# Graph-net kernel, second layer: row stores moved from GpSimd to SyncE, eight of sixteen block loads on ScalarE, half the bias added by a matrix product

**Profiler page.** One profiled execution on the slowest core, in us unless ns is written; L12 is line 12 of the kernel. 1 busy time (PEld: TensorE's weight loads), 2 busy tenths in 40 slices (PEclk: granted clock), 3 DMA queues, 4 the chain that ended last, 5 costly groups with the idle time before them and its releaser, 6 DMA issues. The chain is left out here.

```text
span 1839.7 us, 21047 instructions
## 1 busy us (share of the span) xinstructions
PE 1059.5 (58%) x4207; PEld 853.2 (46%) x4207; DVE 1367.7 (74%) x2252; ACT 666.7 (36%) x1430; POOL 1199.6 (65%) x1301
## 2 busy tenths in 40 slices
PE   0111557667666776676667666622566666666663
PEld 0010335445444554454445544521566666666663
DVE  9468666776677667766776677654799999999897
ACT  0000135555555555555555555420122222222222
POOL 0002677777777777777777777617777777777750
PEclk9999997665665656666655666565555555555555
DMA  5564456445544554455445544533677777777773
GB/s 111 159 260 175 160 152 207 137 142 153 165 136 141 156 164 136 141 158 162 136 142 159 160 139 144 182 108 73 164 192 203 195 189 194 199 195 193 189 177 94
DMA packets 226118, 296.38 MB, mean 161 GB/s; under 512 B 146667, under 2 KB 146963, under 8 KB 225772
## 3 DMA queue, kind: packets, MB, share of 16 engines
q1 hardware_dynamic: 118847, 174.20, 30.3%
q0 software_dynamic: 42336, 54.31, 13.8%
q10 hardware_dynamic: 64788, 66.40, 11.0%
HBM read 157.73 MB, written 137.01 MB: 160 GB/s over the span
## 5 line engine op out<-in xcount | busy, mean ns | idle before, releaser
L655 POOL DMA_INDIRECT ring<-edge_pairs,pair_idx x392 | 377.8, 964 | 176.3 <-issue 117.9
L655 POOL DMA_INDIRECT ring<-xw_table,dst_idx x392 | 373.1, 952 | 156.9 <-issue 115.0
L659 POOL DMA_INDIRECT delta_table<-ring,row_idx x392 | 384.7, 981 | 131.6 <-issue 114.2
L1046 PE MATMUL wide<-feats,w 96*128 96x512 f32 x196 | 192.0, 1081 | 267.7 <-DVE feats L1344 267.7
L787 ACT ACTIVATE wide<-pair_tile,xneg 128x64 f32<-128x64 f32 x720 | 178.3, 299 | 211.5 <-DVE xneg L1359 205.7
L1111 PE MATMUL wide<-pair_tile 128*128 128x64 f32 x800 | 177.2, 423 | 118.3 <-DVE pair_tile L1547 118.3
L1111 PEld LDWEIGHTS wide<-pair_tile 128*128 128x128 f32 x800 | 172.5, 332 | 124.0 <-DVE pair_tile L1547 124.0
L1111 PE MATMUL feat_banks<-pair_tile 128*128 128x64 f32 x768 | 170.1, 423 | 103.2 <-DVE pair_tile L1547 103.2
L1053 PEld LDWEIGHTS p_rows<-w,hidden_ring 128*128 128x128 f32 x784 | 193.0, 330 | 50.6 <-issue 50.6
L1111 PEld LDWEIGHTS feat_banks<-pair_tile 128*128 128x128 f32 x768 | 165.6, 332 | 107.7 <-DVE pair_tile L1547 107.7
L1046 PEld LDWEIGHTS wide<-feats,w 96*128 96x128 f32 x196 | 46.0, 292 | 352.9 <-DVE feats L1344 352.9
(11 more groups left out here) (251 smaller groups left out, 1709.6 us busy)
## 6 DMA issues: line engine op xcount, KB each, us to landing
delta_table<-c_tile SPq DMA_DIRECT2D x49, 512.0 KB, 2.7
pair_tile<-delta_table SPq DMA_DIRECT2D x49, 512.0 KB, 5.7
x_table<-pair_tile ACTq DMA_DIRECT2D x49, 512.0 KB, 4.6
pair_tile<-x_table SPq DMA_DIRECT2D x49, 512.0 KB
pair_tile<-in_x SPq DMA_DIRECT2D x48, 512.0 KB, 4.5
xw_table<-pair_tile SPq DMA_DIRECT2D x44, 512.0 KB, 2.8
pair_tile<-edge_rows SPq DMA_DIRECT2D x441, 32.5 KB
edge_rows<-ring POOLq DMA_DIRECT2D x49, 260.0 KB
```

Source lines behind the costliest of these rows:

```text
L655: pool.indirect_dma_start(out=target, out_offset=None, in_=table, in_offset=bass.IndirectOffsetOnAxis(ap=at, axis=0)).then_inc(ready, 16)
L659: pool.indirect_dma_start(out=table, in_=source, in_offset=None, out_offset=bass.IndirectOffsetOnAxis(ap=at, axis=0)).then_inc(ready, 16)
L1046: pe.matmul(hid_p, w1[:], feats[n][:], start=True, stop=True).then_inc(hid_psum, 1)
```

**Old kernel.**

| What | Value |
|---|---|
| Time, median of 3 runs | 1853.14 us (1844.37 to 1854.11) |
| The profiled execution: its time, its span | 1841.47 us, 1839.7 us |
| Busy over the span: DVE, POOL, PE, ACT | 74%, 65%, 58%, 36% |
| Layer 1, 1400 to 1600 us: DVE, POOL, PE, ACT busy | 182.20, 155.43, 128.11, 47.00 us of 200.00 |
| DMA share in that stretch | 0.73, at 194 GB/s |
| One gather on GpSimd (L655), idle ahead of the next | 0.94 us, 0.30 us |
| One ScalarE copy of 128x512 in the sort (L751) | 0.60 us |
| POOL in layer 0, 170 to 1200 us: instructions, busy | 791, 769.82 us of 1030.00 |

**Reference program.**

```python
def layer0(x, edge_index, edge_attr):            # edge_index = (src, dst)
    row = edge_index[0]
    s = segment_sum(edge_attr, row); m = segment_max(edge_attr, row); c = counts
    h = concatenate([s, where(c > 0, m, 0), s / maximum(c, 1), u[batch]], axis=1)
    return relu(h @ W1 + b1) @ W2 + b2
def layer1(x, edge_index):
    row, col = edge_index
    return relu(segment_sum(x[col], row) @ W.T + b)
x = layernorm(x + layer0(x, edge_index, edge_attr_32))
x = layernorm(x + layer1(x, edge_index))         # x: 100000 x 64, float32
```

**Modification.** SyncE now stores a step's gathered rows (`l1_keep`), and in the same slot loads eight blocks (8 to 15) of the tile two steps back, then the residual of the tile before that one. A flag (`behind`) moves a tile's loads behind all stores if its windows need later rows. ScalarE loads blocks 0 to 7, and waits for fewer stored steps (`need_low`, from block 7). For the lower half of a tile, one product of a row of ones with the bias row opens the PSUM bank, the sums accumulate onto it, and ScalarE takes relu straight from PSUM; the upper half keeps its bias on VectorE. Outside layer 1: six edge groups instead of four are gathered ahead at the start of layer 0; in the sort ScalarE copies only the half of the turned keys that is read from two places, and VectorE reads the other half from PSUM; in the leftover tiles of layer 0 two register loads come earlier and a wait for a store comes later. Declarations and unchanged lines are left out.

```diff
 AHEAD = 4
-AT_ONCE = 2
+EARLY = 6
 STEPS = GROUPS // PER
...
 ROWS = GROUPS * COLS
-SP_WINDOWS = 9
-BATCH = 3
+SP_WINDOWS = 8
+BATCH = 4
+SOON = 2
+SLOT = 2
 ACT_WINDOWS = TROWS - SP_WINDOWS
...
+        def upper_of(keys, dist):
+            return keys.rearrange("p (a t d) -> p a t d", t=2, d=dist)[:, :, 1, :]
         def planned(tile):
...
+            done = sp.value_load(plan[0:1, PLAN:PLAN + 1], min_val=0, max_val=STEPS - 2)
+            left = sp.value_load(plan[0:1, PLAN + 1:PLAN + 2], min_val=1, max_val=STEPS - 1)
             sp.wait_ge(y_ready, 2 * (TURNED - 1))
...
             sp.wait_ge(y_ready, 2 * TURNED)
-            done = sp.value_load(plan[0:1, PLAN:PLAN + 1], min_val=0, max_val=STEPS - 2)
-            left = sp.value_load(plan[0:1, PLAN + 1:PLAN + 2], min_val=1, max_val=STEPS - 1)
             with sp.Fori(0, left) as i:
...
-            sp.wait_ge(need_ready, 1)
-            for t in range(STEPS):
+            def l1_keep(s):
+                sp.wait_ge(l1_gathered[s % RN], 16 * STEP_CHUNKS * (s // RN + 1))
+                sp.wait_ge(coded, s + 1)
+                if s >= 1:
+                    sp.wait_ge(rows_out, 16 * s)
+                sp.dma_start(edge_rows[s * STEP_ROWS:(s + 1) * STEP_ROWS, :].rearrange("(n p t) w -> p n (t w)", n=PER, p=P),
+                             near[s % RN].rearrange("p n t w -> p n (t w)")).then_inc(rows_out, 16)
+            def l1_x1(t):
+                if t >= 2:
+                    sp.wait_ge(z_ready, t - 1)
+                sp.dma_start(x1_in[t % 2], x1_table[tile_rows(t), :].rearrange("(p c) f -> p c f", p=P)).then_inc(x1_back[t % 2], 16)
+            def l1_loads(t):
                 if t >= 2:
                     sp.wait_ge(g_psum, 2 * (t - 1))
-                stored = sp.value_load(need[0:1, t:t + 1], min_val=16, max_val=16 * STEPS)
-                sp.wait_ge(rows_out, stored)
-                sp.sem_inc(sp_stands, 1)
-                for first in range(0, SP_WINDOWS, BATCH):
+                for first in range(ACT_WINDOWS, TROWS, BATCH):
                     firsts = [first_row(sp, t, c) for c in range(first, first + BATCH)]
...
                         sp.dma_start(win[t % 2][:, first + k, :], edge_rows[bass.ds(row, P), :]).then_inc(win_in[t % 2], 16)
-                if t >= 2:
-                    sp.wait_ge(z_ready, t - 1)
-                sp.dma_start(x1_in[t % 2], x1_table[tile_rows(t), :].rearrange("(p c) f -> p c f", p=P)).then_inc(x1_back[t % 2], 16)
-                if t == 2:
+                if t >= 1:
+                    l1_x1(t - 1)
+            sp.wait_ge(need_ready, 2)
+            for s in range(STEPS):
+                l1_keep(s)
+                t = s - SLOT
+                if t >= 0:
+                    later = sp.value_load(behind[0:1, t:t + 1], min_val=0, max_val=1)
+                    with sp.If(later < 1):
+                        l1_loads(t)
+                    with sp.Else():
+                        sp.sem_inc(sp_stands, 1)
+                if s == SOON:
                     sp.wait_ge(counted, 1)
                     sp.dma_start(block_rows[:, 1].unsqueeze(0), before_b, allow_slow_non_contiguous=True).then_inc(before_out, 16)
+            sp.wait_ge(rows_out, 16 * STEPS)
+            for t in range(STEPS):
+                later = sp.value_load(behind[0:1, t:t + 1], min_val=0, max_val=1)
+                with sp.If(later > 0):
+                    l1_loads(t)
+                with sp.Else():
+                    sp.sem_inc(sp_stands, 1)
+            l1_x1(STEPS - 1)
...
             pool.wait_ge(idx_kept, 1)
-            for g in range(AHEAD):
+            for g in range(EARLY):
                 l0_gather(g)
...
                         pool.wait_ge(c0_out[n], 16 * C0_PAIRS)
-                if g + AHEAD < GROUPS:
+                if EARLY <= g + AHEAD < GROUPS:
                     l0_gather(g + AHEAD)
...
-            def l1_keep(s):
-                pool.wait_ge(l1_gathered[s % RN], 16 * STEP_CHUNKS * (s // RN + 1))
-                pool.wait_ge(coded, s + 1)
-                if s >= 1:
-                    pool.wait_ge(rows_out, 16 * s)
-                pool.dma_start(edge_rows[s * STEP_ROWS:(s + 1) * STEP_ROWS, :].rearrange("(n p t) w -> p n (t w)", n=PER, p=P),
-                               near[s % RN].rearrange("p n t w -> p n (t w)")).then_inc(rows_out, 16)
             for s in range(STEPS):
                 l1_gather(s)
-                if s < AT_ONCE:
-                    l1_keep(s)
-                elif s > AT_ONCE:
-                    l1_keep(s - 1)
-            l1_keep(STEPS - 1)
...
                 to = KT[0] if n % 2 == 0 else K[0]
-                act.activation(to[:], p_turn[n % 2], ACT.Copy).then_inc(untangled, 1)
+                d = 2 ** (ROW_LEVELS - 1) if n % 2 else 2 ** (n // 2)
+                act.activation(upper_of(to[:], d), upper_of(p_turn[n % 2], d), ACT.Copy).then_inc(untangled, 1)
...
             act.wait_ge(plan_ready, 1)
+            done = act.value_load(plan[0:1, PLAN:PLAN + 1], min_val=0, max_val=STEPS - 2)
+            left = act.value_load(plan[0:1, PLAN + 1:PLAN + 2], min_val=1, max_val=STEPS - 1)
             for s in range(FIRST, PLAN):
...
-            done = act.value_load(plan[0:1, PLAN:PLAN + 1], min_val=0, max_val=STEPS - 2)
-            left = act.value_load(plan[0:1, PLAN + 1:PLAN + 2], min_val=1, max_val=STEPS - 1)
             turns_keep(TURNED - 1)
...
                     act.wait_ge(g_psum, 2 * (t - 1))
-                stored = act.value_load(need[0:1, t:t + 1], min_val=16, max_val=16 * STEPS)
+                stored = act.value_load(need_low[0:1, t:t + 1], min_val=16, max_val=16 * STEPS)
                 act.wait_ge(rows_out, stored)
...
             def windows(t, first, last):
-                for c in range(SP_WINDOWS + first, SP_WINDOWS + last):
+                for c in range(first, last):
                     row = first_row(act, t, c)
...
                 rows = slice(h * HALF_ROWS, (h + 1) * HALF_ROWS)
-                act.wait_ge(gz_ready, 2 * t + h + 1)
+                if h == 0:
+                    act.wait_ge(g_psum, 2 * t + 1)
+                else:
+                    act.wait_ge(gz_ready, t + 1)
                 if t >= 1:
                     act.wait_ge(z_ready, t)
-                act.activation(gr_p[:, rows, :], gz[:, rows, :], ACT.Relu).then_inc(gr_ready, 1)
+                from_ = gz if h else gp[t % 2]
+                act.activation(gr_p[:, rows, :], from_[:, rows, :], ACT.Relu).then_inc(gr_ready, 1)
...
                 if t + 2 < STEPS:
-                    windows(t + 2, 4, 5)
+                    windows(t + 2, 4, 6)
                 l1_relu(t, 1)
                 if t + 2 < STEPS:
-                    windows(t + 2, 5, ACT_WINDOWS)
+                    windows(t + 2, 6, ACT_WINDOWS)
                 if t >= 1:
...
                 pe.wait_ge(hot_ready, 2 * t + h + 1)
-                if t >= 2:
-                    pe.wait_ge(gz_ready, 2 * (t - 2) + h + 1)
+                if t >= 2 and h == 0:
+                    pe.wait_ge(gr_ready, 2 * (t - 2) + 1)
+                elif t >= 2:
+                    pe.wait_ge(gz_ready, t - 1)
+                if h == 0:
+                    pe.matmul(gp[t % 2][:, 0:HALF_ROWS, :].rearrange("p c f -> p (c f)"), ones_row[:], b_row[:],
+                              start=True, stop=False)
                 for c in range(h * HALF_ROWS, (h + 1) * HALF_ROWS):
-                    ins = pe.matmul(gp[t % 2][:, c, :], hot[t % 2][:, c, :], win[t % 2][:, c, 0:FEAT], start=True, stop=True)
+                    ins = pe.matmul(gp[t % 2][:, c, :], hot[t % 2][:, c, :], win[t % 2][:, c, 0:FEAT], start=h == 1,
+                                    stop=h == 1 or c == HALF_ROWS - 1)
                 ins.then_inc(g_psum, 1)
...
-            def exchange(bufs, cur, dist, mirrored=False, ends_phase=None):
+            def exchange(bufs, cur, dist, mirrored=False, ends_phase=None, lower_keys=None):
...
                 left, right = a[:, :, 0, :], a[:, :, 1, :]
+                if lower_keys is not None:
+                    left = lower_keys.rearrange("p (a t d) -> p a t d", t=2, d=dist)[:, :, 0, :]
                 back = slice(None, None, -1) if mirrored and dist > 1 else slice(None)
...
                 dve.wait_ge(w_turned, 1)
+                mark(dve.tensor_copy(b_row[:].rearrange("a (c f) -> a c f", f=FEAT),
+                                     b_b[0:1, :].unsqueeze(1).broadcast_to([1, HALF_ROWS, FEAT])))
                 link(dve.memset(w_two[:], 0.0))
...
                 for d in range(m, -1, -1):
-                    cur = exchange(KT, cur, 2 ** d, ends_phase=turn_ready if d == 0 else None)
+                    cur = exchange(KT, cur, 2 ** d, ends_phase=turn_ready if d == 0 else None,
+                                   lower_keys=p_turn[0] if d == m else None)
                 dve.wait_ge(untangled, 2 * m + 2)
...
                 for d in range(ROW_LEVELS - 1, -1, -1):
```

(34 more changed lines are left out.)

**Outcome.** The edit cost 2.6% of the run time.

The changed kernel takes 1900.77 us (median of 4, 1899.16 to 1902.03) against 1852.86 us (median of 4, 1844.37 to 1854.11) before: slower by the ratio 1.0265, 95% interval 1.0241 to 1.0289, about 48 us. The traces lie 59.5 us apart (spans of 1899.2 and 1839.7 us), because the profiled execution of before took 1841.47 us, less than any of its four timed runs; parts read from the two traces add up to 59.5 us and not to 48.

What follows compares the result with a forecast made beforehand. The prediction took a circle between ScalarE and VectorE to bound layer 1; its terms, +32 - 8 - 13 = +11 us, shaded to +6 us, gave 1859 us, with a range of 1826 to 1884 us.

Steps and rivals of the forecast that it cites:

- the circle of ScalarE and VectorE: Layer 1: ScalarE's square, windows, relus and deviation, then VectorE's scale and centre, bound it at some 10.9 us a tile.
- the end of layer 1: End of layer 1: the earlier stores should give some 2 us.
- The eighth window: Layer 1, between ScalarE's two relus: 0.70 us a tile over 47 tiles, about +32 us.
- the sum down from +11 to +6 us: All terms: +32 - 8 - 13 = +11 us, shaded to +6 because an issue may partly hide under a relu.
- The case that it set against this: Layer 1: register loads hide under the relu, window 0.3 us or less a tile, rest gives 21 us, about 1842 us.
- One bias less on VectorE gives nothing: Layer 1: VectorE already stands idle 0.73 us until the second relu is done, so no gain.
- GpSimd isn't on the circle: Layer 1: without a 0.75 us store GpSimd's step takes about 10.2 us, not 11, but isn't on the circle.
- -6 and -13 us: Earlier stores at layer 1's beginning, some 6 us gained; sort, six groups ahead and leftover tiles, 13 us together.
- The sort: Sort: 14 half copies on ScalarE, 0.27 us each, -4 us.
- Six groups gathered ahead: Start of layer 0: six groups ahead, one group of four gathers, -5 us.
- The leftover tiles: Leftover tiles of layer 0: -4 us.
- the beginning of layer 1: Layer 1's start: ScalarE held tile 0's relu waiting for tile 2's rows; earlier stores should give some 6 us.

**Why the prediction failed.**

**The main cause.** The change put more work on two engines that issue transfers in program order, at places where the rest waits for them. Two pieces make the measured loss of 48 us. After the last store, SyncE reads the flags of 47 tiles one by one, 45.7 us with nothing issued, before it loads the last two tiles; VectorE waits 34.48 us of it. With one flag read in place of the scan the kernel took 1867.81 us and not 1900.77 us. ScalarE issues an eighth window between its two relus, in the circle of ScalarE and VectorE that sets the length of a tile. That alone, put into the kernel before, cost 37.3 us (1888.16 against 1850.84 us). With both undone the changed kernel took 1852.45 us, the time before. A third piece, the bias product, cost some 14 us more and used up what the rest of the change gained: with its bias back on VectorE the kernel took 1837.27 us.

**The term that failed: the end.** The prediction gave the end of layer 1 a gain of some 2 us. It cost 33.1 us from tile 45 to tile 46, and 1.2 us came back after it; that is some 34 of the 42 us between the predicted 1859 us and the result. The loop stood in the diff, 49 register reads and branches in a row behind the last store; it was taken for the few loads it leads to, and the reads that lead to nothing weren't priced. The range ended at 1884 us, and without this term the measured time lies inside it (1867.81 us).

**The eighth window.** The prediction: it goes into the circle of ScalarE and VectorE, at 0.70 us a tile, +32 us. The mechanism was right. The relus move from 0.91 to 1.85 us apart on average and a tile from 10.94 to 11.81 us, so the 45 tiles cost 37.3 us. Read from four windows in 2.79 us, the price was low: the first window after a relu goes out 0.45 us after the relu's start and mostly hides under it, the second stands in the open. So taking the sum down from +11 to +6 us, because an issue may hide, went the wrong way. The case that it set against this, 0.3 us or less a window and 1842 us, was added up wrongly too: 47 windows at 0.3 us less 21 us give 1846 us.

**One bias less on VectorE gives nothing.** Right as far as it went: in the changed kernel VectorE waits longer for the second relu (2.15 us against 0.73). But the product that replaces the bias was not priced at all. It takes TensorE 2.07 us a tile, more than the 0.68 us operation that it saves on VectorE. With the scan and the eighth window undone it showed: the sums end 1.0 us ahead of ScalarE's square, in place of 2.6 us without the product, and SyncE, which loads only when they are done, sends its row store 2.6 us ahead of the square in place of 4.2. ScalarE waits for neither the sums nor the store. But the register load in front of its windows takes 0.84 us on average in place of 0.28 before the change, and so the windows leave 0.62 us after the square in place of 0.03. In that kernel, between 1405 and 1700 us, the 22 register loads of ScalarE that began 1 to 3 us after a row store took 0.87 us on average, and none of the 162 that began 4 us or more after one took over 0.30 us. In the kernel before with eight windows, where the store drifts through the tile, the slow loads drift with it. No run moved the store alone, so that its transfer slows the load is read from these traces and not shown by an experiment. In the changed kernel the product costs nothing to be seen: the longer tile leaves the store 4.75 us ahead of the square, and the gap is 0.03 us. That is also why taking the eighth window back alone gave 12.7 us and not 37.

**GpSimd isn't on the circle.** Nothing speaks against it: its step went from 10.92 to 10.08 us and no tile became shorter; the shortest, with the bias back on VectorE, took 11.18 us.

**The small gains.** The first tile was centred 9.7 us earlier, where -6 and -13 us had been put down. The sort gave 4.3 us (VectorE's reciprocal after it from 185.08 to 180.74), as predicted. Six groups gathered ahead gave nothing: near 1160 us layer 0 is 3.9 us ahead, less than it had from the sort. The leftover tiles gave 2.2 us of 4, and the beginning of layer 1 another 3.5 of 6.

**What the Trainium skill says.** The Trainium skill, "DMA: Bandwidth & Descriptors", section "Issuing engines are not separate DMA queues", says that issuing from several engines only saves the time to initiate a transfer, usually small against the transfer. How long a window's transfer took no trace here shows; what was small against it was not small for the kernel: with 0.34 us for the issue and 0.28 us for the register read ahead of it, one window of 32.5 KB moved to ScalarE cost about 0.8 us a tile. The Trainium skill, "Advanced Engine Details and Errata", section "Control Flow Timing", gives 51 ns for a branch and 108 ns for a compare and branch; by an estimate from these two, 47 flags would take about 7.5 us. The trace shows 43.1 us for them (1807.34 to 1850.43), so here the measurement decides: of the 0.81 us of a flag, 0.57 us pass before the branch, in the register read and the check of its value (1830.13 to 1830.70), which the two figures don't cover.

**What stays open.** With the scan, the eighth window and the product all undone a tile takes 11.18 us, not 10.94; slower register loads are 0.10 us of that, and the rest isn't traced. Why a register load takes longer for some 3 us after a row store no run tells.

**What to carry to other kernels.**

Price the instructions that skip as well as those that work: a flag that is read and found clear still costs its read and its branch, and a list of them behind the last store is paid in full. Before moving work off an engine, look whether that engine is in the circle; and look what is in the circle where the work arrives, issue slots of the receiving queue included. When undoing one part gives less than it cost alone, another limit is close behind, and the parts have to be taken out together. And when a queue is late, look first whether it waited at all: here a register load had only become slower.

**What the runs showed of the hardware.**

Skipping one flag on SyncE took 0.80 to 0.82 us at most flags and about 1.05 us at every third, of which the read of the flag was 0.27 us. A register load on ScalarE took 0.27 to 0.30 us between 1400 and 1700 us before the change, and in the kernel without the scan and the eighth window 0.87 us on average when it began 1 to 3 us after a row store; between 1506 and 1508 us in that trace, while such a load ran, the DMA engines were 0.98 to 0.99 busy. Busy DMA engines alone didn't do it: before the change, between 1511 and 1512 us, they were as full (1.07) and the load took 0.28 us. A product with a single row of weights (1x128, 512 columns, float32, at the granted clock of 0.50 of this stage, the 1.2 GHz level) took 2.07 us in its two instructions, against 0.68 us for adding the same bias to 128x512 on VectorE.
